# AdaLN block with masked attention weight and NF4 feed-forward on one core: two mask pieces loaded later, their sums made later

## Chip, cores, metric

The kernel runs on one core of a Trainium2 chip. The metric is the device time of one execution in microseconds (us), the median of several runs.

## Reference, cut to what matters

```python
mod = (_silu(L0_c) @ L0_wmod).reshape(B, 6, 1, -1)         # c: 4 x 1024, wmod: 1024 x 6144
sa, ca, ga, sb, cb, gb = (mod[:, i] for i in range(6))
ga = (2 * (ga >= 0) - 1) * jnp.maximum(jnp.abs(ga), 0.25)  # gb likewise
h = _layernorm(x) * (1 + ca) + sa                          # x: 4 x 512 x 1024
block_mask = mask.reshape(32, 32, 32, 32).sum(axis=(1, 3)) > 0
w = weight * repeat(block_mask)                            # weight, mask: 1024 x 1024
x = x + ga * einsum('bsk,nk->bsn', h, w)
h = _layernorm(x) * (1 + cb) + sb
x = x + gb * ffn(h)      # silu(h w1) * (h w2), then w3; weights are NF4 codes, 1024 x 2752 each
```

All products are made in float32 accuracy: each operand is split into a high and a low part, and three matmuls (high x high, high x low, low x high) are added up.

## The kernel before

The program is one instruction stream per engine, written out by hand. The streams meet at semaphores; within a stream nothing overtakes. SyncE (SP) issues every DMA, in the order of the code.

The part around the change is the start, before and during the first two of the 16 token tiles (128 tokens each, `t` in the code).

- **Loads.** `load_x` brings a token tile (512 KB). `load_wmod(j)` brings one of twelve halves (2 MB) of the modulation matrix into one of three buffers; from `j` = 3 on it waits until TensorE has used the buffer (`wmod_used`). Mask and attention weight come in four pieces of 1 MB (`load_mask(j)`, `load_weight(j)`): pieces 0 and 1 make up the first half of the output columns, pieces 2 and 3 the second half. The loads of token tiles 2, 3 and of the extra tile take memory that mask pieces 2 and 3 held, so SP waits for the sums of these pieces (`mask_step`, 6) before it issues them, and all later loads stand behind that wait.
- **Block mask**, once for each half `hb`: VectorE (DVE) sums each mask piece over 32 columns (`sum_mask`), then over rows in a partition (`mask_column`); TensorE (PE) adds groups of partitions with a small matmul (`sum_partitions(hb)`); DVE compares with zero (`block_mask(hb)`).
- **Masked weight.** Pieces 0 and 2 are multiplied by the block mask on GpSimd (POOL), pieces 1 and 3 on DVE (`mask_weight`). ScalarE (ACT) copies each into the high part (`weight_high`, pieces in order), DVE makes the low part (`split_weight`, which counts `w_lo`).
- **Modulation.** PE multiplies the condition with each wmod half (`modulation(j)`). After halves 0 to 3 ACT copies the rows, PE turns them, DVE reads them (`read_mod`). Halves 4 and 5 give the attention gate (`gate(0)` on DVE), which SP stores and loads back, spread over partitions (`load_ga`).
- **Attention input.** For token tile `t`: statistics on DVE, normalising on ACT (`norm1`), transposes on PE (`turn1`), modulation and high part on ACT (`input1`), low part on DVE (`low_part1`).
- **Attention product.** `attend_half(t, hb)` is 24 matmuls of 128x512. For tiles 0 and 1 the first halves stand together, before `modulation(4)` and `modulation(5)`, and the second half of tile 0 waits for `w_lo` 4, all four pieces. Ahead of the first halves PE runs 24 matmuls on the identity (`WARM`; the profile counts two passes each).

After the 16 tiles follow the feed-forward stages, which the change doesn't touch.

Of the kernel before, what the change touches and what calls it, by code (L numbers as in the profile page):

```python
# [76 lines left out]
def adaln_kernel(nc, cT, x, w12q, w12s, w3q, w3s, wT, maskT, wmod, out):  # L77
# [254 lines left out]
    def sums_through(n):  # L332
        return max(q for q, (tile, _) in enumerate(SUMS) if tile == n) + 1
# [56 lines left out]
    def gate_slot(f):  # L390
        _, r, d, j = FINALS[f]
        return 2 * (d - 1) + j // TPB
# [7 lines left out]
    def masked_views(j):  # L400
        w4 = WP[j][:].rearrange("p c (n o) -> p c n o", o=MASK_B)
        m = BMASK[:, NB_HALF * (j // 2):NB_HALF * (j // 2 + 1)]
        return w4, m.unsqueeze(1).unsqueeze(3).broadcast_to([P, C // 2, NB_HALF, MASK_B])
# [5 lines left out]
    with block:  # L409

        @block.sync
        def _(sp):
# [4 lines left out]
            def load_wmod(j):  # L417
                if j >= 3:
                    sp.wait_ge(wmod_used, j - 2)
                m, half = j // 2, j % 2  # L420
                sp.dma_start(WM[j % 3][:], wmod_v[:, 4 * half:4 * half + 4, m * D:(m + 1) * D]).then_inc(wmod_loaded[j % 3], 16)
# [23 lines left out]
            def load_mask(j):  # L445
                sp.dma_start(MP[j][:], piece(mask_v, j)).then_inc(mask_loaded[j], 16)

            def load_weight(j):
                sp.dma_start(WP[j][:], piece(weight_v, j)).then_inc(weight_loaded[j], 16)

            def load_x(t):
                sp.dma_start(x_slot(t)[:], x[rows_of(t), :]).then_inc(x_loaded[t % TPB], 16)
# [9 lines left out]

            load_x(0)
            load_x(1)
            for j in range(4):
                load_mask(j)
            for j in range(3):
                load_wmod(j)
            load_weight(0)
            load_wmod(3)  # L470
            for j in range(1, 4):
                load_weight(j)
            load_wmod(4)
            load_wmod(5)
# [308 lines left out]
        def quarter_in_psum(m, q):  # L783
            return ps[32 * q:32 * q + BATCH, MOD_BANK[m], 0:QUARTER]
# [287 lines left out]
        def _(dve):  # L1072
# [40 lines left out]
            def read_mod(m):  # L1113

                ln, s = m // 3, m % 3
                dve.wait_ge(mod_turned, 2 * ln + s + 1)
                src = ps[:, TURN_BANK[m], 0:C * BATCH].rearrange("p (c b) -> p b c", b=BATCH)
                dve.tensor_scalar(MODS[ln][:, :, s * C:(s + 1) * C], src, float(s), None, ALU.add).then_inc(mod_read, 1)
# [66 lines left out]
            def low_part1(t):  # L1185
                dve.wait_ge(high1, t + 1)
                dve.tensor_tensor(AL[t % 2][:], HM[0][:], AH[t % 2][:].bitcast(F32), ALU.subtract).then_inc(low1, 1)
# [57 lines left out]
            def sum_mask(j):  # L1245
                dve.wait_ge(mask_loaded[j], 16)
                half = C // 2 * (j % 2)
                dve.tensor_reduce(MSUM[:, half:half + C // 2, NB_HALF * (j // 2):NB_HALF * (j // 2 + 1)],
                                  MP[j][:].rearrange("p c (n o) -> p c n o", o=MASK_B),
                                  AXL.X, ALU.add).then_inc(mask_step, 1)  # L1250

            def mask_column(hb):
                cols = slice(NB_HALF * hb, NB_HALF * (hb + 1))
                dve.wait_ge(mask_step, MASK_STEPS * hb + 2)
                dve.tensor_reduce(MCOL[:, cols], MSUM[:, :, cols].rearrange("p c n -> p n c"), AXL.X, ALU.add).then_inc(mask_step, 1)

            def block_mask(hb):
                cols = slice(NB_HALF * hb, NB_HALF * (hb + 1))
                dve.wait_ge(mask_summed, hb + 1)
                dve.tensor_scalar(BMASK[:, cols], ps[:, MASK_BANK, cols], 0.0, None, ALU.is_gt).then_inc(mask_step, 1)  # L1260

            def mask_weight(j):
                dve.wait_ge(weight_loaded[j], 16)
                dve.wait_ge(mask_step, MASK_STEPS * (j // 2 + 1))
                w4, m4 = masked_views(j)
                dve.tensor_tensor(w4, w4, m4, ALU.mult).then_inc(piece_masked[1], 1)

            def split_weight(j):
                dve.wait_ge(w_hi, j + 1)
                dve.tensor_tensor(piece_of(WL, j), WP[j][:], piece_of(WH, j).bitcast(F32),  # L1270
                                  ALU.subtract).then_inc(w_lo, 1)
# [5 lines left out]
            sum_mask(1)  # L1277
            mask_column(0)
            block_mask(0)
            sum_mask(2)  # L1280
            sum_mask(3)
            mask_column(1)
            block_mask(1)
            read_mod(0)
            mask_weight(1)
            split_weight(0)
            read_mod(1)
            split_weight(1)
            low_part1(0)
            mask_weight(3)  # L1290
            low_part1(1)
            split_weight(2)
            split_weight(3)

# [339 lines left out]
            for m in range(MTILES):  # L1634
                i, j = m // JT, m % JT
# [14 lines left out]
        def _(pe):  # L1650
# [4 lines left out]
            def modulation(j):  # L1655

                m, half = j // 2, j % 2
                pe.wait_ge(wmod_loaded[j % 3], 16 * (j // 3 + 1))
                if half == 0:

                    if m == 2:
                        pe.wait_ge(rows_read, 2)
                    elif m == 3:
                        pe.wait_ge(gate_step, 2)
                    elif m >= 4:
                        pe.wait_ge(mod_read, m - 1)
                for cc in range(C // 2):
                    for q in range(4):
                        last = pe.matmul(quarter_in_psum(m, q), SC[:, 4 * half + cc, :],
                                         WM[j % 3][:, cc, q * QUARTER:(q + 1) * QUARTER],  # L1670
                                         start=(half == 0 and cc == 0), stop=(half == 1 and cc == 3))
                last.then_inc(wmod_used, 1)
# [17 lines left out]
            def turn1(t):  # L1690
                pe.wait_ge(normed1, t + 1)
                if t >= 1:
                    pe.wait_ge(modulated1, t)
                turn(4, XN[t % 2][:], turned1)
# [18 lines left out]
            def attend_half(t, hb):  # L1713
                par = t % 2
                if hb == 0:
                    pe.wait_ge(low1, t + 1)
                    if t >= 2:
                        pe.wait_ge(gated, t - 1)
                acc = ps[:, 2 * par + hb, :]
                cols = slice(hb * HALF, (hb + 1) * HALF)  # L1720
                for c in range(C):
                    pe.matmul(acc, AH[par][:, c, :], WH[:, c, cols], start=(c == 0), stop=False)  # L1722
                    pe.matmul(acc, AH[par][:, c, :], WL[:, c, cols], start=False, stop=False)  # L1723
                    last = pe.matmul(acc, AL[par][:, c, :], WH[:, c, cols], start=False, stop=(c == C - 1))  # L1724
                if hb:
                    last.then_inc(attn_done, 1)

            def sum_partitions(hb):
                if hb == 0:
                    pe.wait_ge(consts_made, 2)  # L1730
                pe.wait_ge(mask_step, MASK_STEPS * hb + 3)
                cols = slice(NB_HALF * hb, NB_HALF * (hb + 1))
                pe.matmul(ps[:, MASK_BANK, cols], GROUP[:], MCOL[:, cols], start=True, stop=True).then_inc(mask_summed, 1)

            sum_partitions(0)
            sum_partitions(1)
            modulation(0)
            modulation(1)
            turn_mod(0, 0)
# [4 lines left out]
            for t in range(TILES):  # L1744
                if t == 0:
                    turn1(1)
                    for _ in range(WARM):
                        pe.matmul(ps[:, 7, 0:P], IDENT[:], IDENT[:], start=True, stop=True)
                    pe.wait_ge(w_lo, 2)
                    attend_half(0, 0)  # L1750
                    attend_half(1, 0)
                    modulation(4)
                    modulation(5)
                    pe.wait_ge(w_lo, 4)
                    attend_half(0, 1)
                else:
                    if t + 1 < TILES:
                        turn1(t + 1)
                    if t in (4, 7):
                        turn_mod(t // 3 + 2, t // 3 + 1)  # L1760
                    if t > 1:
                        attend_half(t, 0)
                    attend_half(t, 1)
                for j in {1: (6, 7), 5: (8, 9), 8: (10, 11)}.get(t, ()):
                    modulation(j)
                if t - 1 >= HALF_TILES:
                    turn2(t - 1 - HALF_TILES)
# [138 lines left out]
```

## Time and profile before

| | us |
|---|---|
| median of 3 runs | 1610.67 |
| lowest of 3 runs | 1610.35 |
| profiled execution, own time | 1607.51 |
| its span, first to last instruction | 1605.5 |

The third run of the three took 3195.47 us and is the highest. The profiled execution was 3.2 us shorter than the median; 2.0 us of its own time lie outside the span. Times in the rows below are microseconds from the start of the span.

### The profile page before, as it was taken

The numbers are of one execution on the slowest core, as the hardware profiler recorded it, in microseconds if no ns is written. First come the engines' busy times: TensorE is split into PE (matmuls) and PEld (weight loads), VectorE is DVE, ScalarE is ACT, GpSimd is POOL, SyncE is SP. The second block draws the span as 40 slices with busy tenths as digits, with TensorE's granted clock in tenths as the row PEclk, the third lists the DMA queues.
The fourth block names the chain that finished last, engine by engine and source line by source line (L and its number), as shares of the span: only waits on it lengthen the run. The fifth ranks groups of instructions, "written<-read, shape, count | busy, mean of one in ns | idle before, by whom it ended". The sixth has DMA issues, their size and how long they took to land.

```text
span 1605.5 us, 19163 instructions
## 1 busy us (share of the span) xinstructions
PE 1548.8 (96%) x7216; PEld 1271.7 (79%) x7216; DVE 1036.7 (65%) x1496; ACT 986.5 (61%) x1280; POOL 10.6 (1%) x11
## 2 busy tenths in 40 slices
PE   2889999999999999999999999999999999999998
PEld 1667788888888888888887888878887888888887
DVE  3677786655445565447655656656767757967777
ACT  1455665998988888884778797877634333323320
POOL 1100000000000000000000000000000000000000
PEclk9899999999999999999999999999999999999999
DMA  9874421565446554443657576666787958958866
GB/s 370 340 259 153 179 92 68 186 213 180 162 148 206 177 175 146 157 139 122 223 197 236 197 236 206 214 226 212 239 308 285 327 182 297 346 185 301 311 214 209
DMA packets 170091, 345.97 MB, mean 215 GB/s; under 512 B 14728, under 2 KB 65288, under 8 KB 170000
## 3 DMA queue, kind: packets, MB, share of 16 engines
q1 hardware_dynamic: 170000, 344.76, 62.3%
q8 instruction: 57, 0.93, 0.2%
q14 instruction: 34, 0.28, 0.0%
HBM read 249.77 MB, written 94.93 MB: 215 GB/s over the span
## 4 chain that ended last, share of the span: by engine, by line
PE 67%; ACT 17%; DVE 8%; issue 3%; DMA 3%; SPq 1%; DVEq 0%; ACTq 0%
ACT w_raw L812 10%; PE ps L1789 10%; PE ps L1788 10%; PE ps L1787 10%; PE ps L1860 8%; PE ps L1862 8%; PE ps L1861 8%; ACT stream_hi L957 4%; PE ps L1722 3%; PE ps L1724 3%; PE ps L1723 3%; DVE up_c L1420 2%; DMA wmod<-wmod 2%; DVE stream_lo L1398 2%; PE ps L1686 2%
## 5 line engine op out<-in xcount | busy, mean ns | idle before, releaser
L802 ACT ACTIVATE w_raw<-w_raw 128x1024 f32<-128x1024 f32 x287 | 304.6, 1061 | 9.0
L1787 PE MATMUL ps<-ffn_in_hi,w_hi 128*128 128x512 f32 x688 | 268.6, 390 | 0.0
L1789 PE MATMUL ps<-ffn_in_hi,w_lo 128*128 128x512 f32 x688 | 267.8, 389 | 0.0
L1788 PE MATMUL ps<-ffn_in_lo,w_hi 128*128 128x512 f32 x688 | 267.7, 389 | 0.0
L1798 PE MATMUL ps<-x_m_hi,stream_hi 128*128 128x512 f32 x604 | 237.0, 392 | 6.0 <-DVE stream_lo L1398 5.8
L1860 PE MATMUL ps<-t_hi,s_hi 128*128 128x512 f32 x616 | 239.7, 389 | 2.2 <-DVE s_lo L1522 2.2
L1861 PE MATMUL ps<-t_lo,s_hi 128*128 128x512 f32 x616 | 239.6, 389 | 0.0
L1862 PE MATMUL ps<-t_hi,s_lo 128*128 128x512 f32 x616 | 239.6, 389 | 0.0
L1800 PE MATMUL ps<-x_m_hi,stream_lo 128*128 128x512 f32 x604 | 236.3, 391 | 0.0
L1799 PE MATMUL ps<-x_m_lo,stream_hi 128*128 128x512 f32 x604 | 236.3, 391 | 0.0
L1019 ACT ACTIVATE s_hi<-s_raw 128x1408 fp32r<-128x1408 f32 x56 | 77.4, 1383 | 233.2 <-DVE s_raw L1517 188.8
L812 ACT ACTIVATE w_raw<-w_raw 128x1024 f32<-128x1024 f32 (+1 forms) x154 | 163.5, 1061 | 4.9
L1077 DVE SCALAR_TENSOR_TENSOR w_raw<-w_raw,w_scale 128x1024 f32<-128x1024 f32 x41 | 50.3, 1226 | 175.1 <-ACT w_raw L802 175.1
L1789 PEld LDWEIGHTS ps<-ffn_in_hi,w_lo 128*128 128x128 f32 x688 | 129.1, 188 | 26.8
L1788 PEld LDWEIGHTS ps<-ffn_in_lo,w_hi 128*128 128x128 f32 x688 | 129.2, 188 | 26.6
L1787 PEld LDWEIGHTS ps<-ffn_in_hi,w_hi 128*128 128x128 f32 x688 | 129.2, 188 | 26.6
L1798 PEld LDWEIGHTS ps<-x_m_hi,stream_hi 128*128 128x128 f32 x604 | 114.2, 189 | 32.2 <-DVE stream_lo L1398 8.5
L1860 PEld LDWEIGHTS ps<-t_hi,s_hi 128*128 128x128 f32 x616 | 115.6, 188 | 26.5 <-DVE s_lo L1522 2.6
L1861 PEld LDWEIGHTS ps<-t_lo,s_hi 128*128 128x128 f32 x616 | 115.6, 188 | 24.1
L1862 PEld LDWEIGHTS ps<-t_hi,s_lo 128*128 128x128 f32 x616 | 115.7, 188 | 24.0
L1800 PEld LDWEIGHTS ps<-x_m_hi,stream_lo 128*128 128x128 f32 x604 | 114.1, 189 | 23.9
L1799 PEld LDWEIGHTS ps<-x_m_lo,stream_hi 128*128 128x128 f32 x604 | 114.1, 189 | 23.7
(134 smaller groups left out, 2092.3 us busy)
## 6 DMA issues: line engine op xcount, KB each, us to landing
s_raw<-h_d SPq DMA_DIRECT2D x96, 704.0 KB, 5.3
stream_raw<-t_d SPq DMA_DIRECT2D x150, 256.0 KB, 4.9
t_d<-combined SPq DMA_DIRECT2D x106, 256.0 KB, 2.6
wmod<-wmod SPq DMA_DIRECT2D x12, 2048.0 KB, 16.5
t_raw<-w_d SPq DMA_DIRECT2D x88, 256.0 KB, 6.3
w_codes<-w12q SPq DMA_DIRECT2D x41, 512.0 KB, 5.1
h_d<-h_tile SPq DMA_DIRECT2D x44, 256.0 KB, 2.4
w_d<-w_raw SPq DMA_DIRECT2D x22, 512.0 KB, 3.0
```

What stands on the lines that cost most here:

```text
L802: act.activation(RAWF[r], RAWF[r] if j else RQ[r][:], ACT.Prelu, bias=bias, scale=sign, alpha=slope).then_inc(line_ready, 1)
L812: act.activation(E3[p][0:rows, :], (E3 if j else E3Q)[p][0:rows, :], ACT.Prelu, bias=bias, scale=sign, alpha=slope).then_inc(w3_line, 1)
L1019: act.activation(SH[p][:], SR[p][:, 1], ACT.Copy).then_inc(s_hi, 1)
L1787: pe.matmul(acc, RH[r][:, k, :], HH[:, b, k, :], start=(k == 0), stop=False)
L1788: pe.matmul(acc, RH[r][:, k, :], HL[:, b, k, :], start=False, stop=False)
L1789: last = pe.matmul(acc, RL[r][:, k, :], HH[:, b, k, :], start=False, stop=(k == C - 1))
L1798: pe.matmul(acc, th[:, k, :], xh[:, k, :], start=(first and k == 0), stop=False)
L1799: pe.matmul(acc, th[:, k, :], xl[:, k, :], start=False, stop=False)
L1800: last = pe.matmul(acc, tl[:, k, :], xh[:, k, :], start=False, stop=(stop and k == HALF_C - 1))
L1860: pe.matmul(acc, SH[p][:, k, :], TH[place(i)][k][:], start=(k == 0), stop=False)
L1861: pe.matmul(acc, SH[p][:, k, :], TL[place(i)][k][:], start=False, stop=False)
L1862: last = pe.matmul(acc, SL[p][:, k, :], TH[place(i)][k][:], start=False, stop=(k == HC - 1))
```

## The change

SP now loads mask pieces 2 and 3 behind the fourth wmod half and weight piece 1, not ahead of the first wmod half. DVE makes their sums later: `sum_mask(2)` behind the low part of attention input tile 0, `sum_mask(3)`, `mask_column(1)` and `block_mask(1)` behind that of tile 1; the low part of tile 1 now stands ahead of `mask_weight(3)`. On PE `sum_partitions(1)` moves from the program's start to behind the first halves of the attention product of tiles 0 and 1, ahead of `modulation(4)`. No instruction and no DMA is added or removed.

```diff
             load_x(0)
             load_x(1)
-            for j in range(4):
+            for j in range(2):
                 load_mask(j)
             for j in range(3):
                 load_wmod(j)
             load_weight(0)
             load_wmod(3)
-            for j in range(1, 4):
+            load_weight(1)
+            for j in range(2, 4):
+                load_mask(j)
+            for j in range(2, 4):
                 load_weight(j)
             load_wmod(4)
             load_wmod(5)
...
             block_mask(0)
-            sum_mask(2)
-            sum_mask(3)
-            mask_column(1)
-            block_mask(1)
             read_mod(0)
             mask_weight(1)
             split_weight(0)
             read_mod(1)
             split_weight(1)
             low_part1(0)
+            sum_mask(2)
+            low_part1(1)
+            sum_mask(3)
+            mask_column(1)
+            block_mask(1)
             mask_weight(3)
-            low_part1(1)
             split_weight(2)
             split_weight(3)
...
             sum_partitions(0)
-            sum_partitions(1)
             modulation(0)
...
                     attend_half(0, 0)
                     attend_half(1, 0)
+                    sum_partitions(1)
                     modulation(4)
                     modulation(5)
                     pe.wait_ge(w_lo, 4)
```

SP before, from the first mask load on (mask_piece_60 to 63 are pieces 0 to 3, weight_piece_64 to 67 likewise, wmod_57 to 59 the three wmod buffers):

```order
L446 DMA mask_piece_60<-maskT 128x4x512
L446 DMA mask_piece_61<-maskT 128x4x512
L446 DMA mask_piece_62<-maskT 128x4x512
L446 DMA mask_piece_63<-maskT 128x4x512
L421 DMA wmod_57<-wmod 128x4x1024
L421 DMA wmod_58<-wmod 128x4x1024
L421 DMA wmod_59<-wmod 128x4x1024
L449 DMA weight_piece_64<-wT 128x4x512
L421 DMA wmod_57<-wmod 128x4x1024 [waits wmod_used]
L449 DMA weight_piece_65<-wT 128x4x512
```

SP of the changed kernel, the same place:

```order
L446 DMA mask_piece_60<-maskT 128x4x512
L446 DMA mask_piece_61<-maskT 128x4x512
L421 DMA wmod_57<-wmod 128x4x1024
L421 DMA wmod_58<-wmod 128x4x1024
L421 DMA wmod_59<-wmod 128x4x1024
L449 DMA weight_piece_64<-wT 128x4x512
L421 DMA wmod_57<-wmod 128x4x1024 [waits wmod_used]
L449 DMA weight_piece_65<-wT 128x4x512
L446 DMA mask_piece_62<-maskT 128x4x512
L446 DMA mask_piece_63<-maskT 128x4x512
L449 DMA weight_piece_66<-wT 128x4x512
```

Mask pieces 2 and 3 moved behind four wmod halves and two weight pieces; weight piece 2 has the same bytes ahead of it as before.

DVE of the changed kernel, from the low part of the weight's piece 1 on (attn_in_lo_80 and 81 are the low parts of token tiles 0 and 1):

```order
L1273 TENSOR_TENSOR attn_w_lo<-weight_piece_65,attn_w_hi 128x4x512 [waits w_hi]
L1190 TENSOR_TENSOR attn_in_lo_80<-modulated_186,attn_in_hi_78 128x1024 [waits high1]
L1251 TENSOR_REDUCE mask_sums<-mask_piece_62 128x4x16 [waits mask_loaded_2]
L1190 TENSOR_TENSOR attn_in_lo_81<-modulated_186,attn_in_hi_79 128x1024 [waits high1]
L1251 TENSOR_REDUCE mask_sums<-mask_piece_63 128x4x16 [waits mask_loaded_3]
L1258 TENSOR_REDUCE mask_column<-mask_sums 128x16 [waits mask_step]
L1263 TENSOR_SCALAR block_mask<-ps 128x16 [waits mask_summed]
L1269 TENSOR_TENSOR weight_piece_67<-weight_piece_67,block_mask 128x2048 [waits mask_step,weight_loaded_3]
L1273 TENSOR_TENSOR attn_w_lo<-weight_piece_66,attn_w_hi 128x4x512 [waits w_hi]
```

The four rows of the second half's mask (L1251 twice, L1258, L1263) stood before right behind the first half's `block_mask`; now they stand behind both low parts, or one of them between, and ahead of the second half's weights.

PE of the changed kernel, from the last matmuls of the first halves on:

```order
L1726 MATMUL ps<-attn_w_lo,attn_in_hi_79 128x512
L1727 MATMUL ps<-attn_w_hi,attn_in_lo_81 128x512
L1736 MATMUL ps<-mask_column,four_partition_groups 128x16 [waits mask_step]
L1672 MATMUL ps<-wmod_58,silu_c 4x256 [waits rows_read,wmod_loaded_1]
L1672 MATMUL ps<-wmod_58,silu_c 4x256 x15
L1672 MATMUL ps<-wmod_59,silu_c 4x256 [waits wmod_loaded_2]
L1672 MATMUL ps<-wmod_59,silu_c 4x256 x15
L1725 MATMUL ps<-attn_w_hi,attn_in_hi_78 128x512 [waits w_lo]
```

The small matmul of the mask (L1736) stood before as the second instruction of PE's program; now 48 matmuls of the first halves are ahead of it, and the second half of tile 0 (last row) follows 32 matmuls later.

## Rows read from the trace of the kernel before

**Rows 1.** Windows: us, busy of each engine, granted clock (PEclk), DMA share, GB/s.

```profile
0.00:110.00 110.00, 68.87 (x510) 49.62 (x511) 66.00 (x108) 38.75 (x66) 10.63 (x11) 0.91 0.85 322
110.00:1605.00 1495.00, 1479.93 (x6708) 1222.11 (x6706) 970.67 (x1389) 947.73 (x1215) 0.00 (x0) 1.00 0.61 208
```

**Rows 2.** Chain that ended last, 0 to 130 us: start, us, what.

```profile
5.54 17.10 DMA wmod<-wmod
22.69 3.24 PE ps L1669 x32
25.95 15.86 DMA wmod<-wmod
```

**Rows 3.** Timeline, start of PE: start, us, line, operation, idle before it.

```profile
21.53 0.61 PE L1733 MATMUL ps<-mask_column,four_partition_groups 128*128 128x16 f32 x2 [5.05 <-DVE mask_column L1255]
22.17 0.17 DVE L1260 TENSOR_SCALAR block_mask<-ps 128x16 f32<-128x16 f32 x1 [0.70 <-PE ps L1733]
...
27.80 1.91 PE L1669 MATMUL ps<-wmod,silu_c 128*4 128x256 f32 x32 [1.93 <-DMA wmod<-wmod]
...
54.10 6.46 PE L1748 MATMUL ps<-identity 128*128 128x128 f32 x48
```

**Rows 4.** Windows: the stretch in which mask pieces were moved.

```profile
5.50:9.40 3.90, 0.00 (x0) 0.00 (x0) 3.37 (x14) 1.44 (x2) 0.00 (x0) 1.00 1.02 372
```

**Rows 5.** Timeline, 0 to 110 us: weight pieces on POOL, DVE, ACT; PE's first half.

```profile
35.74 3.64 POOL L781 TENSOR_TENSOR weight_piece<-weight_piece,block_mask 128x2048 f32<-128x2048 f32 x1 [33.02 <-DMA weight_piece<-wT]
...
46.75 2.29 DVE L1270 TENSOR_TENSOR attn_w_lo<-weight_piece,attn_w_hi 128x2048 fp32r<-128x2048 f32 x1
46.95 1.90 ACT L892 ACTIVATE attn_w_hi<-weight_piece 128x2048 fp32r<-128x2048 f32 x1
...
47.36 5.17 POOL L781 TENSOR_TENSOR weight_piece<-weight_piece,block_mask 128x2048 f32<-128x2048 f32 x1 [7.99 <-DMA weight_piece<-wT]
...
49.05 5.63 DVE L1270 TENSOR_TENSOR attn_w_lo<-weight_piece,attn_w_hi 128x2048 fp32r<-128x2048 f32 x1
...
60.31 0.48 PE L1722 MATMUL ps<-attn_w_hi,attn_in_hi 128*128 128x512 f32 x1
...
61.73 4.50 DVE L1270 TENSOR_TENSOR attn_w_lo<-weight_piece,attn_w_hi 128x2048 fp32r<-128x2048 f32 x2 [0.58 <-ACT attn_w_hi L892]
```

**Rows 6.** Timeline of PE, 68.5 to 91 us.

```profile
71.38 3.64 PE L1669 MATMUL ps<-wmod,silu_c 128*4 128x256 f32 x64
74.94 0.50 PE L1722 MATMUL ps<-attn_w_hi,attn_in_hi 128*128 128x512 f32 x1
...
80.55 1.04 PE L1686 MATMUL ps<-identity,normed 128*128 128x128 f32 x8
```

**Rows 7.** Timeline of DVE, 45 to 130 us.

```profile
66.15 0.69 DVE L1151 BATCH_NORM_STATS2 stats<-x 128x6 f32<-128x512 f32 x1
...
68.97 0.16 DVE L1182 SCALAR_TENSOR_TENSOR neg_mean_rstd<-mean_var,rstd_fine 128x1 f32<-128x1 f32 x1
75.08 1.71 DVE L1135 COPY gate<-ps 4x256 f32<-4x256 f32 x4 [5.95 <-PE ps L1669]
...
80.75 1.23 DVE L1213 COPY normed_again<-ps 128x1024 f32<-128x1024 f32 x1
85.65 1.22 DVE L1187 TENSOR_TENSOR attn_in_lo<-modulated,attn_in_hi 128x1024 fp32r<-128x1024 f32 x1 [3.67 <-ACT attn_in_hi L856]
...
90.82 1.22 DVE L1228 TENSOR_TENSOR normed_again<-normed_again,attn_gate 128x1024 f32<-128x1024 f32 x1
```

**Rows 8.** Windows, as Rows 1, in WARM and behind a gap of PE.

```profile
54.30:56.00 1.70, 1.70 (x10) 1.70 (x9) 1.70 (x3) 0.09 (x1) 0.00 (x0) 0.50 1.03 410
56.00:58.00 2.00, 2.00 (x20) 2.00 (x19) 2.00 (x1) 2.00 (x7) 0.00 (x0) 0.99 1.03 410
...
107.70:109.70 2.00, 2.00 (x9) 2.00 (x10) 1.97 (x3) 1.95 (x2) 0.00 (x0) 0.50 0.59 164
```

**Rows 9.** Timeline of PE, 60 to 130 us: the gap itself.

```profile
107.70 1.97 PE L1686 MATMUL ps<-identity,normed 128*128 128x128 f32 x8 [4.52 <-ACT normed L838]
```

## Prediction

> **What bounds the kernel now.** I began with the windows. From 110 us on TensorE is busy 1479.93 of 1495 us; in the first 110 us it is busy only 68.87 [rows 1]. So what comes late at the start is late at the end, us for us, and only the first 110 us can give anything back. Next, the chain of waits at the start [rows 2]: it goes through the wmod loads. The first wmod half is issued at 5.54 and takes 17.10 us, because 4 MB of mask and 1 MB of tokens are ahead of it; its modulation at 22.69 frees the buffer for the fourth half, issued at 25.95 and 15.86 us under way. Everything up to the first halves of the attention product (60.31 us, [rows 5]) follows from that. Then the timeline: PE runs WARM from 54.10 for 6.46 us [rows 3], the first halves to 71.38, modulations 4 and 5 in 3.64 us, and the second half of tile 0 from 74.94 without a wait [rows 6]. It finds its weights ready: DVE finished the last low part at 61.73 + 4.50 = 66.2 us [rows 5], 8.7 us early. That slack is what the change spends.
>
> **The change, part by part.**
>
> *Loads.* Two pieces (2 MB) leave the way of the first four wmod halves. A wmod half has the same size, and two of them in a row came 27.80 − 22.69 = 5.11 us apart [rows 2, 3]. Where mask pieces were moving, the rate was 372 GB/s [rows 4]: 2.10 MB / 372 GB/s = 5.6 us. I take 5.3 us, with both as ends. Weight piece 1 comes as much earlier; weight pieces 2 and 3 and wmod 4 and 5 have the same bytes ahead as before and come when they came. WARM and with it the first halves start at 60.31 − 5.3 = 55.0 us. DVE is no obstacle: the low part of piece 1, which took 5.63 us while POOL ran [rows 5], has POOL out of its way.
>
> *Mask sums on DVE.* The four instructions move behind the low parts of tiles 0 and 1. The reduce of a piece reads 2048 elements per partition; the nearest row is DVE's operation on as many, 2.29 us [rows 5]. Tile 1's matmuls start half of 11.07 us behind those of tile 0 (below), at 60.5, and found their low part ready before; that gap and WARM are the cover for the sum that now stands ahead of that low part, and I cost it at nothing (without the cover: 2.3 us). Low part 1 done by 60.5, sum 3 and the column by 63.2 at the latest, by 57 if ACT and DVE just move with the loads. SP's loads of tiles 2, 3 and the extra tile wait for these sums and go out only then. Behind them on SP stand wmod 6, the early codes (which also wait for the mask matmul) and wmod 7. The tokens of tile 2 are wanted at 79 us in the new timetable, modulation 6 comes behind the second half of tile 1: some 16 us of cover, cost nothing; without it, one load of 512 KB, a quarter of the 5.11 us above, 1.3 us.
>
> *The mask matmul on PE.* It now stands behind 48 matmuls. These take 71.38 − 60.31 = 11.07 us [rows 5, 6], so they end at 66.1; matmul and comparison took 22.17 + 0.17 − 21.53 = 0.81 us [rows 3], block mask at 66.9. DVE has been waiting for it since 57 to 63 us, with `mask_weight(3)`, both low parts, the statistics of tile 2 and `gate(0)` queued behind.
>
> *The second half's weights.* They start only now; before, POOL's piece 2 was done at 52.53. POOL's multiply alone takes 3.64 us, DVE's operation of this shape 2.29, ACT's copy 1.90, the last two low parts 4.50 [rows 5]. POOL and DVE are released by the same semaphore and do not run side by side: POOL's second multiply, begun at 47.36 while DVE was at work until 49.04, took 5.17, and DVE's next, begun at 49.05, took 5.63, ending about 2.2 us behind POOL [rows 5]. Each seems to wait for the other's whole instruction. With DVE first: 2.29 + 3.64 + 1.90 + 4.50 = 12.33 us, weights ready at 79.2. With POOL first: 3.64 + 2.29 + 4.50 = 10.43 (ACT's copy lies beside DVE's multiply), ready at 77.3. I take DVE first, since it has just made the block mask itself and stands at the wait, while POOL must be told; no row shows which is quicker.
>
> The Trainium skill, "SBUF — State Buffer", section "Who interferes with whom", says that a Vector instruction with two SBUF inputs contends with a GpSimd instruction that reads SBUF, and that whoever issues first holds the port for its whole instruction. The 5.17 and 5.63 us agree; by that rule the sum is one of the two above, and were the engines free of each other it would be 3.64 + 1.90 + 4.50 = 10.04.
>
> *Second half of tile 0.* PE is through with modulations 4 and 5 at 66.1 + 0.6 + 3.6 = 70.4 and then idles 8.9 us. It restarts at 79.2 instead of 74.94: **+4.3 us**.
>
> *Clock.* Behind a gap of 4.52 us [rows 9] the granted clock was 0.50 from 107.70 for at least 2 us [rows 8]; the transposes took 1.97 us against 1.04 at full clock [rows 6, 9]. A gap of 8.9 us should do the same to the second half: 2 to 4 us at 1.2 GHz cost 1 to 2 us, I take 1.5. Ends: 0 (no drop) and 2.0. **+1.5 us.**
>
> *Further on.* From there everything hangs on PE's transposes of tile 2: ACT's input, then DVE's low part, at 85.65 + 5.8 = 91.4 us [rows 7]. DVE comes from 79.2 through statistics (66.15 to 69.13, 2.98 us), gate (75.08 to 80.75, 5.67) and the copy (1.23) at 89.1, so it waits, as before. The gate itself ends at 87.9, 7.1 us later than before. Its way through memory and back had at most 90.82 − 80.75 = 10.1 us before its use [rows 7]; now there are 8.7. This could cost 0 to 1.4 us; I take 0, since the wmod loads then ahead of it on the DMA queues go out earlier now (PE starts modulation 4, which frees the first buffer, at 66.7 instead of 71.38). From 91.4 on the order is that of before, moved by one amount.
>
> Sum: 4.3 + 1.5 = **+5.8 us**. Against the profiled execution's 1607.51 us that is 1613.3; that execution was 3.2 us under the median, so the median goes from 1610.67 to **1616.5 us**. WARM adds an end of its own: at clock 0.50 ten of its passes took 1.70 us, at 0.99 twenty took 2.00 [rows 8], so 48 passes lie between 4.8 and 8.2 us, and with 6.46 before, −1.7 or +1.7 us.
>
> **Rivals.**
>
> *POOL first, or side by side.* +2.4 or +2.0 instead of +4.3; with the clock +3.9 or +3.5: 1614.5. For it: nothing shows that DVE wins the race. Against it: DVE waits on a counter that its own last instruction moved.
>
> *The lead is kept.* The loads come 5.3 us earlier; if the second half's weights did not hold PE up, all later work would keep that, 1610.67 − 5.3 = 1605.4 us, faster than before. It decides at the weights: they would have to be ready when PE ends modulation 5, at 70.4, that is 3.5 us after the block mask. For it: 8.7 us of slack before. Against it: the shortest path is 10.0 us, and the matmul can't overtake 48 others on PE. Even the shortest path with WARM's 1.7 us and no clock loss gives only +0.3, so this needs a sum that I have read wrongly.
>
> *The lead does not come.* If the wmod loads gain nothing (the queues move them no sooner), the first halves stay at 60.31, the mask comes at 72.2, the weights at 84.5: +9.6, with the clock +11.1, 1621.8 us. Against it: DMA share 1.02 while the pieces move [rows 4], and the wmod chain waits for landings alone.
>
> **How the numbers follow.** Forecast (DVE first) 0.53, POOL first or side by side 0.30, lead kept or nearly 0.06, lead missing 0.05, and 0.06 for the forecast with a late gate or a longer low clock, up to 1620. The low end is POOL first with a quick WARM, 1610.67 + 2.2 − 1 for the executions' own spread, 1611.5; the high end 1620. That leaves out little over 1 in 10. About 2%, 32 us here, is what a measurement of this kernel can tell from no change, and no case comes near it: faster 0.01, same 0.98, slower 0.01.
>
> **What would show it.** Right: first modulation near 17.4 us; first halves near 55; split of piece 1 at 2.3 us; the mask matmul at 66 directly behind the first halves; PE idle for 7 to 9 us ahead of the second half of tile 0, with DVE's low part as what ended it; POOL's second multiply at 5.9 us, if DVE wins, or DVE's at 5.9; clock 0.5 behind the gap; gap and shift unchanged from 110 us on. Wrong: no gap there, a first modulation still at 22 us, or a wait of DVE for the gate or for a token load.

## Result, and the profile after

| | before | changed |
|---|---|---|
| median, us | 1610.66 | 1613.88 |
| lowest, us | 1608.19 | 1612.38 |
| ratio of the times | | 1.0029, 95% interval 1.002 to 1.0037 |

The changed kernel is slower by 3.2 to 6.0 us (the interval on 1610.66; 4.7 by the ratio itself, 3.2 between the medians), inside what was forecast and far under 2%. The profiled execution of the changed kernel happens to be the longest of its ten (1618.25 us, span 1616.2), so its stages are read here one by one and not its length. Two executions of 3195.47 and 2826.51 us of the kernel before are out of the comparison.

The windows of the changed kernel, the same columns as in [rows 1]:

```profile
0.00:110.00 110.00, 71.92 (x500) 50.81 (x500) 60.17 (x94) 35.54 (x62) 9.10 (x11) 0.86 0.81 305
110.00:1616.00 1506.00, 1483.18 (x6716) 1224.66 (x6716) 976.67 (x1403) 951.43 (x1218) 0.00 (x0) 0.99 0.61 207
```

PE is busy 3 us more in the first 110 us than before and has done less: 500 instructions against 510. The granted clock fell from 0.91 to 0.86.

The timeline of PE, changed kernel, start of the program:

```profile
17.75 3.60 PE L1672 MATMUL ps<-wmod,silu_c 128*4 128x256 f32 x32 [1.46 <-DMA wmod<-wmod]
...
37.10 3.28 PE L1672 MATMUL ps<-wmod,silu_c 128*4 128x256 f32 x32 [4.99 <-DMA wmod<-wmod]
...
49.69 7.38 PE L1750 MATMUL ps<-identity 128*128 128x128 f32 x48
...
67.82 0.29 PE L1736 MATMUL ps<-mask_column,four_partition_groups 128*128 128x16 f32 x2
68.03 3.64 PE L1672 MATMUL ps<-wmod,silu_c 128*4 128x256 f32 x64
78.64 0.79 PE L1725 MATMUL ps<-attn_w_hi,attn_in_hi 128*128 128x512 f32 x1 [6.97 <-DVE attn_w_lo L1273]
...
86.89 1.04 PE L1689 MATMUL ps<-identity,normed 128*128 128x128 f32 x8
...
114.04 1.97 PE L1689 MATMUL ps<-identity,normed 128*128 128x128 f32 x8 [4.52 <-ACT normed L841]
```

The first wmod half is there 4.9 us earlier than in [rows 2] (17.75 against 22.69) and the wait for the fourth ends at 37.10. The mask matmul comes at 67.82. Then the new wait: PE idles 6.97 us until DVE's low part of the weight, and the second half of tile 0 starts at 78.64, not 74.94 [rows 6]. Its end, marked by the next transposes, is at 86.89 instead of 80.55, and the later gap at 114.04 instead of 107.70 [rows 9]: 6.34 us both times, with the same 4.52 us of waiting in front. What happens in between has moved as a block.

The chain of waits of the changed kernel between these points:

```profile
67.98 0.14 PE ps L1736 x2
...
68.14 0.19 DVE block_mask L1263
...
68.42 5.76 DVE weight_piece L1269
74.18 4.42 DVE attn_w_lo L1273 x2
...
78.64 0.79 PE ps L1725
```

The same stretch in the timelines of POOL, DVE and ACT:

```profile
68.40 3.64 POOL L784 TENSOR_TENSOR weight_piece<-weight_piece,block_mask 128x2048 f32<-128x2048 f32 x1 [33.98 <-DVE block_mask L1263]
68.42 5.76 DVE L1269 TENSOR_TENSOR weight_piece<-weight_piece,block_mask 128x2048 f32<-128x2048 f32 x1
...
72.07 1.91 ACT L895 ACTIVATE attn_w_hi<-weight_piece 128x2048 fp32r<-128x2048 f32 x1 [17.83 <-POOL weight_piece L784]
74.11 4.48 DVE L1273 TENSOR_TENSOR attn_w_lo<-weight_piece,attn_w_hi 128x2048 fp32r<-128x2048 f32 x2
74.21 1.91 ACT L895 ACTIVATE attn_w_hi<-weight_piece 128x2048 fp32r<-128x2048 f32 x1 [0.24 <-DVE weight_piece L1269]
```

POOL starts 0.02 us ahead of DVE and takes its 3.64 us as if alone; DVE's multiply takes 5.76 instead of 2.29. It ends at 74.18, 2.1 us behind POOL.

The windows of the changed kernel around the gap (columns as above):

```profile
74.00:78.60 4.60, 0.00 (x0) 0.00 (x0) 4.60 (x4) 1.91 (x1) 0.00 (x0) 0.51 1.01 382
78.60:84.00 5.40, 5.36 (x13) 4.20 (x14) 4.80 (x16) 1.45 (x2) 0.00 (x0) 0.50 0.83 337
84.00:86.90 2.90, 2.90 (x14) 2.34 (x13) 2.83 (x3) 0.00 (x0) 0.00 (x0) 0.95 0.01 4
```

In the gap the granted clock goes to its lower level, 1.2 GHz (0.51 from 74 us on), and stays there until 84 us. Thirteen matmuls of the second half take 5.4 us, the remaining eleven 2.9.

### The profile page after: what moved, and what is told of

The parts are those of the page before. It is cut to its first block, busy times and chain, and to the rows that moved or that the text cites. A ratio compares the mean times of both kernels' runs of the same rounds, so it can differ in the third digit from the quotient of the medians.

```text
span 1616.2 us, 19163 instructions
## 1 busy us (share of the span) xinstructions
PE 1555.1 (96%) x7216; PEld 1275.5 (79%) x7216; DVE 1036.8 (64%) x1496; ACT 987.0 (61%) x1280; POOL 9.1 (1%) x11
## 4 chain that ended last, share of the span: by engine, by line
PE 65%; ACT 18%; DVE 9%; DMA 4%; issue 3%; SPq 1%; DVEq 0%; ACTq 0%
ACT w_raw L815 11%; PE ps L1790 10%; PE ps L1791 10%; PE ps L1792 10%; PE ps L1863 8%; PE ps L1865 8%; PE ps L1864 8%; ACT stream_hi L960 4%; PE ps L1725 3%; PE ps L1727 3%; PE ps L1726 3%; DVE up_c L1423 2%; DMA wmod<-wmod 2%; DVE stream_lo L1401 2%; PE ps L1689 2%
## 5 line engine op out<-in xcount | busy, mean ns | idle before, releaser
L1801 PEld LDWEIGHTS ps<-x_m_hi,stream_hi 128*128 128x128 f32 x604 | 113.8, 188 | 33.8 <-DVE stream_lo L1401 10.2
```

The costliest lines, as they stand in the source:

```text
L1801: pe.matmul(acc, th[:, k, :], xh[:, k, :], start=(first and k == 0), stop=False)
```

## Experiments

Each kernel is the changed one with one edit, unless said otherwise; all ran beside the kernel before (median 1610.56 us in the first four, 1610.45 in the last two). The changed kernel's 1613.88 us was taken at another time, beside a kernel before of 1610.66; where a difference to it is given between medians and by the ratios, the one by the ratios is the safer. All differences are under 2% and are read from the intervals and the traces.

**1. The mask matmul between the two first halves.**

```diff
                     attend_half(0, 0)
+                    sum_partitions(1)
                     attend_half(1, 0)
-                    sum_partitions(1)
```

> The changed kernel with one edit: the mask matmul of the second half stands between the first halves of tiles 0 and 1 instead of behind both. Theory (the mask matmul's place on PE sets when the second half's weights are made): block mask 5.5 us earlier, at about 63 us, weights 10.1 us later at 73, PE restarts at 73 instead of 78.6 with a gap of 1.5 us, the clock stays at full speed, so 5.5 + 2.6 = about 8 us less than the changed kernel, some 1606 us, 3 to 4 us under the kernel before. Rival (the loss comes from the late token loads and what stands behind them on SP): these wait for the mask sums, which don't move, so the time stays within 1 us of the changed kernel's 1614.

Measured 1608.67 us, ratio to before 0.999 (0.9981 to 0.9999). PE's timeline:

```profile
61.60 0.29 PE L1736 MATMUL ps<-mask_column,four_partition_groups 128*128 128x16 f32 x2
...
67.38 3.64 PE L1672 MATMUL ps<-wmod,silu_c 128*4 128x256 f32 x64
72.44 0.50 PE L1725 MATMUL ps<-attn_w_hi,attn_in_hi 128*128 128x512 f32 x1 [1.43 <-DVE attn_w_lo L1273]
...
78.04 1.04 PE L1689 MATMUL ps<-identity,normed 128*128 128x128 f32 x8
```

The gap shrinks to 1.43 us (1.5 expected), and the second half takes 5.6 us at full clock. In the traces the transposes come 8.9 us earlier (78.04 against 86.89), about as expected; the time falls only 5.2 us between medians, 6.3 by the ratios, and why is not shown. The clock loss at least is no oddity of the one profiled execution: behind the gaps of experiments 3, 4 and 6 the second half took 7.8 to 8.3 us too. SP's token loads did not move (57.80 us, 57.72 in the changed kernel), so the rival falls.

**2. The mask matmul right behind WARM.** Two edits: on DVE the sums move ahead of the low part of tile 1, so that they are done by then.

```diff
             sum_mask(2)
-            low_part1(1)
             sum_mask(3)
             mask_column(1)
+            low_part1(1)
             block_mask(1)
...
+                    sum_partitions(1)
                     pe.wait_ge(w_lo, 2)
                     attend_half(0, 0)
                     attend_half(1, 0)
-                    sum_partitions(1)
```

> The changed kernel with the mask matmul right behind WARM, ahead of both first halves, and on DVE the sum of piece 3 and the column sum ahead of the low part of tile 1. Theory: block mask at about 58 us, weights ready at 68, ahead of the end of modulation 5 at 72; no gap, no clock loss. The second half starts at 71.5 to 72.4 instead of 74.94 in the kernel before: 1607 to 1608 us, 2.5 to 3.5 us faster than before, 6 to 7 faster than the changed kernel, and 0 to 1.5 us better than the version with the matmul between the halves. Rival (the lead of the wmod loads is lost further on, in the DVE chain of tiles 1 to 3): no faster than the kernel before.

Measured 1604.39 us, ratio to before 0.9965 (0.9952 to 0.9977): faster than both kernels, by 3.7 to 7.7 us against before, and faster than the 1607 to 1608 us expected. PE and DVE:

```profile
56.15 0.29 PE L1736 MATMUL ps<-mask_column,four_partition_groups 128*128 128x16 f32 x2
...
67.40 3.64 PE L1672 MATMUL ps<-wmod,silu_c 128*4 128x256 f32 x64
70.96 0.50 PE L1725 MATMUL ps<-attn_w_hi,attn_in_hi 128*128 128x512 f32 x1
...
76.57 1.04 PE L1689 MATMUL ps<-identity,normed 128*128 128x128 f32 x8
...
103.72 1.97 PE L1689 MATMUL ps<-identity,normed 128*128 128x128 f32 x8 [4.52 <-ACT normed L841]
...
62.46 4.48 DVE L1273 TENSOR_TENSOR attn_w_lo<-weight_piece,attn_w_hi 128x2048 fp32r<-128x2048 f32 x2
```

The weights are ready at 66.9, ahead of PE, and PE goes from modulation 5 to the second half at 70.96 without a wait. The lead that the loads bring reaches the transposes at 76.57 (80.55 before, [rows 6]) and the later gap at 103.72 (107.70, [rows 9]): 3.98 us at both, so nothing of it is lost in tiles 1 to 3. The median gains 6.2 us; 4.0 of them have their place here, the rest I can't place; 4.0 lies inside the interval of 3.7 to 7.7.

**3. DVE first.**

```diff
                 pool.wait_ge(weight_loaded[j], 16)
+                if j == 2:
+                    pool.wait_ge(piece_masked[1], 2)
```

> The changed kernel with POOL's multiply of piece 2 made to wait for DVE's multiply of piece 3. This is the order that the forecast took. Theory (they exclude each other, and POOL goes first in the changed kernel): DVE's multiply back to 2.29 us, POOL's 3.64 behind it, weights 12.3 us behind the block mask instead of 10.1, PE restarts 2.0 to 2.2 us later, time +2 us on the changed kernel, about 1616. Rival (they run side by side, and DVE's 5.76 us has another cause): weights ready at 2.29 + 3.64 + 1.9 + 4.5 as well, but DVE's multiply would still take over 4 us and the restart would come 4 us later.

Measured 1616.14 us, ratio to before 1.004 (1.0025 to 1.0055), 2.3 us over the changed kernel between medians, 1.8 by the ratios. The interval overlaps the changed kernel's (1.002 to 1.0037), so what shows the difference is the trace. DVE, POOL and PE:

```profile
68.62 2.29 DVE L1271 TENSOR_TENSOR weight_piece<-weight_piece,block_mask 128x2048 f32<-128x2048 f32 x1
76.70 4.49 DVE L1275 TENSOR_TENSOR attn_w_lo<-weight_piece,attn_w_hi 128x2048 fp32r<-128x2048 f32 x2 [5.78 <-ACT attn_w_hi L897]
...
71.09 3.64 POOL L786 TENSOR_TENSOR weight_piece<-weight_piece,block_mask 128x2048 f32<-128x2048 f32 x1 [35.79 <-DVE weight_piece L1271]
...
81.25 0.79 PE L1727 MATMUL ps<-attn_w_hi,attn_in_hi 128*128 128x512 f32 x1 [9.37 <-DVE attn_w_lo L1275]
...
89.57 1.04 PE L1691 MATMUL ps<-identity,normed 128*128 128x128 f32 x8
```

DVE's multiply is back at 2.29 us; from there to the restart it is 12.6 us, against the 12.33 forecast for this order and 10.2 in the changed kernel. This is the course that the forecast had named the likeliest; in the trace it costs 2.4 us over the other order, near the 1.9 between the forecast's two sums, and the times agree with that.

**4. The old order of loads, the new places of the mask sums and the mask matmul.**

```diff
-            for j in range(2):
+            for j in range(4):
                 load_mask(j)
...
             load_wmod(3)
-            load_weight(1)
-            for j in range(2, 4):
-                load_mask(j)
-            for j in range(2, 4):
+            for j in range(1, 4):
                 load_weight(j)
```

> The changed kernel with SP's order of loads put back: all four mask pieces ahead of wmod. The mask sums on DVE and the mask matmul on PE stay where the change put them. Theory (the loads bring 5 us, the late mask matmul costs about 11 with the clock): first halves at 60 us again, mask 72, weights 82, PE restarts at 82.3 with a gap of 6 to 7 us, time 1610.7 + 7.4 + 2 = 1619 to 1621, 5 us slower than the changed kernel. Rival (the loads bring nothing): 1614, as the changed kernel.

Measured 1620.61 us, ratio to before 1.0065 (1.005 to 1.0081), 6.7 us over the changed kernel. PE's timeline:

```profile
42.03 3.59 PE L1669 MATMUL ps<-wmod,silu_c 128*4 128x256 f32 x32 [5.75 <-DMA wmod<-wmod]
...
71.52 0.29 PE L1733 MATMUL ps<-mask_column,four_partition_groups 128*128 128x16 f32 x2
71.74 3.64 PE L1669 MATMUL ps<-wmod,silu_c 128*4 128x256 f32 x64
82.35 0.79 PE L1722 MATMUL ps<-attn_w_hi,attn_in_hi 128*128 128x512 f32 x1 [6.97 <-DVE attn_w_lo L1270]
...
90.12 1.04 PE L1686 MATMUL ps<-identity,normed 128*128 128x128 f32 x8
```

The fourth wmod half is back at 42 us and the gap is the same 6.97 us. So the two halves of the change work against each other: the loads are worth 6.7 us between medians (5.8 by the ratios, 0.0036 x 1610.6), the mask matmul behind the first halves, with the sums that moved with it, costs 10. The traces place 3.5 to 5.1 us of the loads' worth: the mask matmul, at 71.52 here, came between 66.45 and 68.02 in the four profiles that have the new loads and the matmul behind both first halves.

**5. The gap filled.** 30 matmuls on the identity, with unused results, behind modulation 5. The wait in front of them is for ACT's work on tile 1, which was done by 53 us.

```diff
                     modulation(5)
+                    pe.wait_ge(modulated1, 2)
+                    for _ in range(30):
+                        pe.matmul(ps[:, 5, 0:P], IDENT[:], IDENT[:], start=True, stop=True)
                     pe.wait_ge(w_lo, 4)
```

> The changed kernel with 30 more matmuls on the identity (60 passes, about 6 us at full clock) on PE behind modulation 5, in the time in which it waits for the second half's weights; their result is not used. Theory (part of the loss is the clock that falls in the gap): the restart stays at 78.6 or so, the granted clock stays at 1.00, the second half of tile 0 takes 5.6 us instead of 8.25, time 1.5 to 2.6 us under the changed kernel's 1613.9, so 1611.3 to 1612.4. Rival (the second half is slow for another reason, or later stages take up the difference): 1614, as the changed kernel.

Measured 1611.77 us, ratio to before 1.0008 (0.9998 to 1.0018), 2.1 us under the changed kernel between medians, 3.4 by the ratios. The filler on PE, the weights on DVE, and the windows:

```profile
70.52 6.96 PE L1759 MATMUL ps<-identity 128*128 128x128 f32 x60
...
73.02 4.48 DVE L1273 TENSOR_TENSOR attn_w_lo<-weight_piece,attn_w_hi 128x2048 fp32r<-128x2048 f32 x2
...
74.00:78.60 4.60, 4.53 (x36) 4.15 (x35) 4.60 (x4) 1.04 (x1) 0.00 (x0) 1.00 1.00 392
78.60:84.00 5.40, 5.40 (x30) 4.58 (x28) 4.80 (x15) 1.45 (x2) 0.00 (x0) 1.00 0.69 278
```

The filler ends at 77.48, the weights at 77.50: it covers the wait and adds nothing to it. The granted clock stays at 1.00, its upper level of 2.4 GHz. The wait for the weights is still there, and what falls away, 2.1 to 3.4 us, is the clock's share of the loss. The interval stays clear of the changed kernel's, 1.002 to 1.0037.

**6. Both multiplies of the second half on DVE.** POOL makes piece 0 only; ACT's wait for piece 2 is put on DVE's counter.

```diff
-            for j in (0, 2):
+            for j in (0,):
...
+            mask_weight(2)
             mask_weight(3)
```

> The changed kernel with both multiplies of the second half on DVE, piece 2 first; POOL makes only piece 0. Theory (POOL's 3.64 us and the exclusion are in the chain): weights ready 4 x 2.25 = 9.1 us behind the block mask instead of 10.2, the restart 1.1 us earlier, time 1612.5 to 1613. Rival (POOL and DVE do not exclude each other and the chain is set by ACT's two copies alone, 3.8 us and the rest): no change, 1614.

Measured 1612.41 us, ratio to before 1.0012 (1.0003 to 1.0022), 1.5 us under the changed kernel (2.7 by the ratios; the two intervals just overlap). PE and DVE:

```profile
76.00 0.80 PE L1726 MATMUL ps<-attn_w_hi,attn_in_hi 128*128 128x512 f32 x1 [5.70 <-DVE attn_w_lo L1273]
...
84.23 1.04 PE L1690 MATMUL ps<-identity,normed 128*128 128x128 f32 x8
...
67.05 4.49 DVE L1269 TENSOR_TENSOR weight_piece<-weight_piece,block_mask 128x2048 f32<-128x2048 f32 x2
71.46 4.49 DVE L1273 TENSOR_TENSOR attn_w_lo<-weight_piece,attn_w_hi 128x2048 fp32r<-128x2048 f32 x2
```

Two multiplies on DVE take 4.49 us, less than the one that waited for POOL, and the restart comes 8.95 us behind the start of the multiplies instead of 10.2. Here the second engine only made the chain longer.

## Why the prediction was right, point by point

- **Where the time goes: right.** The new bound is the mask matmul's place behind 48 matmuls. Experiment 1 moves it alone and takes 5.2 us off (6.3 by the ratios); experiment 2 moves it further up, with DVE's sums, and takes all of the gap off.
- **The loads: right in kind.** The forecast was 5.3 us. The first wmod half came 4.9 us earlier, the fourth 4.7 (37.10 against 41.84); in the times they are worth 6.7 us between medians, 5.8 by the ratios (experiment 4).
- **WARM: part of its range was needed.** The first halves started at 56.8 instead of the forecast's 55.0. About half of that went at low clock: WARM took 7.38 us, not 6.46 [rows 3], 0.9 of the 1.7 us more that the prediction had allowed. In the other profiles with the new loads it took 6.23 to 6.89 us, so this belongs to the execution and not to the change.
- **POOL or DVE first: the wrong one of the two.** "I take DVE first, since it has just made the block mask itself" failed. POOL won by 0.02 us and the chain was 10.2 us, the rival's price (10.43). Experiment 3 forces the forecast's order and shows that the difference was sized about right: 2.4 us in the trace, 1.9 between the two sums.
- **Restart: +3.7 us, forecast +4.3.** The first halves were 1.8 us later than forecast, matmul and comparison of the mask took 0.4 us, not 0.8 (halves' end at 56.83 + 11.07 = 67.9, block mask at 68.3), and the chain behind it was 2.0 us shorter: together −0.6. That it came this near is luck: the wrong order and the late first halves cancelled.
- **Clock: too small.** Forecast +1.5 us, ends 0 and 2.0. In the profiled execution the second half took 8.25 us against 5.61, so +2.6, beyond the upper end; behind the gaps of experiments 3, 4 and 6 it was +2.7, +2.2 and +2.6. In the times, by experiment 5, 2.1 us between medians and 3.4 by the ratios. The drop lasted from the gap to 84 us, longer than in the row on which the term rested [rows 8].
- **Gate and token loads at nothing: right.** DVE took tile 2's tokens at once at 78.51 and the gate at 97.16 without a wait. SP issued the gate's load 1.75 us after its store (87.06 to 88.81), not 5.0 as before (80.75 to 85.77). The wmod loads ahead of it were out of the way: the DMA share was 0.01 from 84.0 to 86.9 us (windows above).

```profile
87.06 0.34 SPq L489 DMA_DIRECT2D gates_d<-gate  x1
88.81 0.36 SPq L492 DMA_DIRECT2D attn_gate<-gates_d  x1
```

- **The sum: inside the range, but nearer to the rival.** +5.8 us forecast; +6.34 in the profiled execution at 114 us; +3.2 us between medians and 3.2 to 6.0 by the interval. The median of 1613.88 lies 2.6 us under the 1616.5 that was named and 0.6 under the 1614.5 of the rival in which POOL goes first, which is the order that happened. Two slips in its sums change nothing: by its own terms the modulations end at 70.3, not 70.4, and 1610.67 + 2.2 − 1 is 1611.9, not 1611.5. The 2% that it gave as what a measurement can tell is far too wide: the interval here reaches about 0.1% to either side. In the profiled execution, a long one, 4.4 us more follow after 114 us. Of these, 0.6 us go at low clock behind the gap at 114 us (the seventh matmul behind it starts at 118.37, 6.95 us later than before, 111.42). Another 3.4 us are PE's waits for DVE in the later stages, which the change doesn't touch (before, then changed):

```profile
PE ps L1798 <- DVE stream_lo L1398: 5.8, 5, 1.9
PE ps L1860 <- DVE s_lo L1522: 2.2, 1, 2.2
...
PE ps L1801 <- DVE stream_lo L1401: 7.1, 5, 1.9
PE ps L1863 <- DVE s_lo L1525: 4.3, 1, 4.3
```

In the profile of experiment 2, the shortest execution of the eight profiled, these waits are 6.9 and 3.0 us, so they don't go with the change. Why the ten executions differ by up to 6 us was not settled. WARM, the same 48 passes, took between 6.23 us (experiment 6) and 7.38 us in the profiles of this study, with the granted clock over them at 0.88 and 0.73, so the clock alone makes them differ by 1 us there; one profile for each kernel is too few to say more.

## What to carry over

A transfer that moves up brings its gain only as far as the next in-order queue lets it through: before a small step is moved behind a big block on the busiest engine, follow who waits for it, and set the whole chain behind it against the work that is left to cover it. Here the same loads, with the small matmul behind WARM instead of behind the first halves and DVE's sums in time for it, turn a loss of 4.7 us by the ratio into a gain of 5.6. Where two engines are released by one semaphore and may exclude each other, price both orders, since here a margin of 0.02 us decided.

## What the runs showed of the hardware beyond that

POOL, released by DVE's own instruction through a semaphore, started ahead of DVE (68.40 against 68.42 us), and so it did in experiments 1, 2, 4 and 5, by 0.02 to 0.03 us each time. DVE's multiply then took 5.76 to 5.78 us, 3.64 to 3.66 of POOL's and 2.1 of its own. The Trainium skill ("SBUF — State Buffer", section "Who interferes with whom") says that a VectorE instruction with two SBUF inputs contends with a GpSimd instruction that reads SBUF, and calls the shared ports an exclusive lock. The trace agrees: DVE's multiply ended 2.1 us behind POOL's, close to the 2.29 us that it takes alone. ACT's copy ran beside DVE's multiply at its usual 1.91 us.
